# The LSTM cell summed and transposed by TensorE in place of VectorE

## The diff under test

The two products go to TensorE as stationary operands, in four tiles of 32 by 32; constants move through them: the first four columns of an identity for one product, half of them for the other. The results accumulate in PSUM, which gives the sum already transposed, and ScalarE reads it there. VectorE still adds the products for the next step, but its transpose of the cell is gone. The new matmuls stand behind the x part of the next gates and ahead of filler and side work; they also wait until ScalarE has read the output gate. The constants add 8 columns to one load.

```diff
-             ("wout_h", 128, 128), ("b_out", 128, 128), ("b_ih", 128, 512), ("b_hh", 128, 512), ("rowmask", 2, 4 * 32),
+             ("wout_h", 128, 128), ("b_out", 128, 128), ("turn", 128, 2 * B), ("b_ih", 128, 512), ("b_hh", 128, 512), ("rowmask", 2, 4 * 32),
...
+        cell = [ps[:, bank, 304:304 + B] for bank in GATES]
...
             if t + 1 < T:
                 l_gates_x(t + 1)
+            pe.wait_ge(l_o_ready, t + 1)
+            for part in range(2):
+                for j in range(4):
+                    rows = slice(32 * j, 32 * j + 32)
+                    mm = nc.tensor.matmul(cell[t % 2][rows], l_uv[rows, part, :], v["turn"][rows, cut(part, B)], start=part == 0, stop=part == 1)
+                    if part == j == 0:
+                        mm.wait_op(l_uv_ready, t + 1, GE)
+            mm.then_inc(l_ct_ready, 1)
             l_fill(SHORT.get(3 * t, 0) if pending(3 * t) else FILL_BEFORE)
...
-            nc.vector.transpose(l_ct[:, :], l_tt[:, 4, :]).wait_op(l_cell_ready, t + 1, GE).then_inc(l_ct_ready, 1)
...
-            nc.scalar.activation(l_tc[:, :], l_ct[:, 0:B], ACT.Tanh, scale=0.5).wait_op(l_ct_ready, t + 1, GE).then_inc(l_tc_ready, 1)
+            nc.scalar.activation(l_tc[:, :], cell[t % 2], ACT.Tanh, scale=0.5).wait_op(l_ct_ready, t + 1, GE).then_inc(l_tc_ready, 1)
...
+        "turn": np.concatenate([np.tile(np.eye(32, B, dtype=np.float32), (4, 1)), np.tile(np.float32(0.5) * np.eye(32, B, dtype=np.float32), (4, 1))], 1),
```

More of the change, by code:

```diff
@@ L729, in build @@
         l_uv = sb("l_uv", [128, 2, 32])
-        l_ct, l_ot = sb("l_ct", [128, 32]), sb("l_ot", [128, 32])
+        l_ot = sb("l_ot", [128, 32])
         l_tc = sb("l_tc", [128, B])
```

## What the kernel has to compute

```python
def attend(h):
    q = h @ Wq.T
    scores = jnp.einsum('bc,bsc->bs', q, context)
    alpha = jax.nn.softmax(scores, axis=-1)
    ctx = jnp.einsum('bs,bsc->bc', alpha, context)
    return jnp.tanh(jnp.concatenate([ctx, h], axis=-1) @ Wout.T + b_out)

def step(carry, x_t):
    h, c, attn = carry
    inp = jnp.concatenate([x_t, attn], axis=-1)
    gates = inp @ W_ih.T + b_ih + h @ W_hh.T + b_hh
    i, f, g, o = jnp.split(gates, 4, axis=-1)
    c = jax.nn.sigmoid(f) * c + jax.nn.sigmoid(i) * jnp.tanh(g)
    h = jax.nn.sigmoid(o) * jnp.tanh(c)
    out = attn_out = attend(h)
    return ((h, c, attn_out), out)
```

## Where the time went without the edit

| what | value |
|---|---|
| time, median of 3 | 497.1 us (496.35 to 497.83) |
| span of the profiled execution, slowest core | 495.9 us |
| TensorE matmul busy | 391.8 us (79%) |
| VectorE busy | 267.1 us (54%) |
| ScalarE busy | 162.1 us (33%) |
| `l_ct` transpose, L875, in the chain that ended last | 2% |
| `l_tc` tanh, L891, x64, mean | 207 ns |
| filler matmuls, L822, x222 | 55.8 us busy |

### One profiled run, no edit

The page is one execution under the profiler, slowest core; times in us unless marked ns, Lnnn a source line. Parts: engine busy times, 40 slices in busy tenths (PEclk is TensorE's granted clock), DMA queues, the critical chain, the costliest instruction groups (busy, mean ns, idle before and its releaser), DMA issues.

```text
span 495.9 us, 18273 instructions; the slowest of 8 cores (491.1 to 495.9 us)
## 1 busy us (share of the span) xinstructions
PE 391.8 (79%) x7780; PEld 264.3 (53%) x7780; DVE 267.1 (54%) x1057; ACT 162.1 (33%) x598; POOL 56.8 (11%) x183
## 2 busy tenths in 40 slices
PE   3477887797888888899989988886798856557897
PEld 2365455553544554566656554444687634344575
DVE  0321656647575566667765565664264456363554
ACT  2026343322434332323332233343215243262111
POOL 1550015240111010430012002000100000000000
PEclk9985999977899997869996679996579555995789
DMA  8200343333220000000000000000000000000000
GB/s 223 75 4 1 87 117 111 111 78 96 84 75 3 3 3 3 2 3 3 3 4 1 3 3 3 1 3 2 2 0 3 1 2 0 1 3 1 1 2 11
DMA packets 3825, 14.04 MB, mean 28 GB/s; under 512 B 544, under 2 KB 672, under 8 KB 3488
## 3 DMA queue, kind: packets, MB, share of 16 engines
q1 hardware_dynamic: 3744, 12.87, 9.3%
HBM read 12.73 MB, written 0.13 MB: 26 GB/s over the span
## 4 chain that ended last, share of the span: by engine, by line
PE 49%; DVE 25%; ACT 14%; issue 8%; DMA 2%; POOL 1%; POOLq 0%; SPq 0%; DVEq 0%
PE ps L828 5%; PE ps L822 5%; PE ps L839 4%; PE ps L859 4%; ACT l_p L893 4%; DVE l_uv L873 3%; DVE l_pt L882 3%; ACT l_tt L889 3%; PE ps L304 2%; DVE l_ct L875 2%; ACT l_tc L891 2%; DVE l_tt L874 2%; DVE l_nmax L880 2%; PE ps L1098 2%; DVE l_hm L878 2%
## 5 line engine op out<-in xcount | busy, mean ns | idle before, releaser
L822 PE MATMUL ps<-l_fill 128*128 128x384 bf16 x222 | 55.8, 369 | 0.8 <-ACT ln_r L186 0.4
L839 PE MATMUL ps<-l_cq,l_hm 128*4 128x64 f32 x512 | 20.2, 234 | 24.6 <-DVE l_hm L878 24.3
L893 ACT ACTIVATE l_p<-ps,l_nmax 128x65 f32<-128x65 f32 x64 | 20.4, 318 | 53.1 <-DVE l_nmax L880 52.9
L873 DVE SCALAR_TENSOR_TENSOR l_uv<-l_tt 128x64 f32<-128x64 f32 x64 | 16.3, 255 | 35.1 <-ACT l_tt L889 35.1
L896 ACT ACTIVATE l_y<-ps,l_rcp 128x32 f32<-128x32 f32 x64 | 18.5, 289 | 39.7 <-PE ps L859 38.1
L889 ACT ACTIVATE l_tt<-ps 128x96 f32<-128x96 f32 x64 | 16.1, 252 | 45.3 <-PE ps L828 45.1
L828 PE MATMUL ps<-pack_lstm,l_attn 128*4 128x128 f32 x504 | 27.6, 294 | 3.1 <-DVE l_attn L885 1.7
L822 PEld LDWEIGHTS ps<-l_fill 128*128 128x128 bf16 x222 | 19.8, 106 | 18.7 <-issue 10.7
L844 PE MATMUL ps<-pack_lstm,l_hm 128*32 128x128 f32 x512 | 29.4, 303 | 0.0
L814 PE MATMUL ps<-pack_lstm,xn 128*4 128x128 f32 x512 | 28.8, 302 | 0.3 <-DVE xn L193 0.3
L881 DVE TENSOR_TENSOR l_ch<-l_cw,ps 128x256 f32<-128x256 f32 x64 | 26.9, 421 | 3.0 <-PE ps L844 2.8
(11 more groups left out here) (393 smaller groups left out, 863.9 us busy)
## 6 DMA issues: line engine op xcount, KB each, us to landing
pack_moe<-in_moe SPq DMA_DIRECT2D x16, 433.0 KB, 3.7
pack_lstm<-in_lstm SPq DMA_DIRECT2D x1, 1634.5 KB, 15.0
pack_attn<-in_attn SPq DMA_DIRECT2D x1, 1048.5 KB, 8.5
pack_mid<-in_mid SPq DMA_DIRECT2D x2, 485.5 KB, 3.6
pack_mid<-in_mid SPq DMA_DIRECT2D x2, 485.0 KB, 3.7
pack_first<-in_first SPq DMA_DIRECT2D x1, 448.0 KB, 3.4
pack_ffn<-in_ffn SPq DMA_DIRECT2D x1, 402.5 KB, 9.1
out_x<-pack_first SPq DMA_DIRECT2D x1, 128.0 KB, 1.7
```

The lines of the kernel that those rows point to most:

```text
L822: nc.tensor.matmul(ps[:, SC, 128:128 + FILL], l_fill16[:, 0:128], l_fill16[:, 0:FILL], start=True, stop=True)
L839: mm = nc.tensor.matmul(score[32 * j:32 * j + B, 0:T], l_hm[:, cut(j, B)], l_cq[:, cut(j, T)], start=False, stop=True)
L873: nc.vector.scalar_tensor_tensor(l_uv[:, :, :], l_tt[:, 0:2, :], 1.0, l_tt[:, 2:5:2, :], ALU.add, ALU.mult).wait_op(l_tanh_ready, t + 1, G ...
L893: nc.scalar.activation(l_p[:, :], score, ACT.Exp, bias=l_nmax[:, :], accum_out=l_sum[:, :]).wait_op(l_max_ready, t + 1, GE).then_inc(l_exp ...
```

## Expected

One dependent chain of some 4.3 us a step, run 64 times, was taken as the bound. A shorter chain against later TensorE work, partly absorbed by idle time, gave +0.12 us a step, about 8 us more: 505 us, range 496 to 513.

## Measured

The edit cost 4.7% of the run time.

The changed kernel takes 521.1 us (518.7 to 521.5, 4 runs) against 497.5 us in the same comparison: a ratio of 1.0474, 95% interval 1.0432 to 1.0516. That is slower by about 23.6 us, nearly 0.37 us for each of the 64 steps, and above the top of the forecast range.

A forecast was written before the change was run, and what follows sets the result against it.

The forecast's parts named there:

- the sum for what a step loses: Per recurrence step, later TensorE work less absorbed idle time and chain gain: +0.12 us, 64 times, about 8 us more.
- The chain from products to tanh: Cell's products to tanh: 0.50 us becomes 0.43, saving about 0.07, perhaps 0.10; over 64 steps 4.5 to 6.5 us.
- TensorE's filler or side work starts about 0.6 us later: In TensorE's order, this work stands behind matmuls waiting for the products, so starts near 332.48, not 331.86, 0.6 us later.
- the issue of sixteen instructions: On TensorE each step, the new matmuls need about 0.2 us of issue, estimated from the attention context's sixteen.
- The other side, 491 us: Idle time before the scores swallows the shift, 0.1 us a step stays gained: about 491 us; chance of faster 0.14.

## Afterwards

### Why the prediction had the direction right and the size wrong

The prediction was 505 us with a range of 496 to 513; the kernel took 521.1 us, 23.6 us more than before. From the first h to the last it took 22.8 us more, the mean of the 8 cores, and all losses of steps below are of that kind. The step that failed is the sum for what a step loses: 0.12 us, 8 us in all. It was 0.23 us a step over the last 47 steps and 0.76 over the first 16, and there a term was missing from the sum: TensorE's waits for its own instructions.

The main cause is that the new matmuls wait for the cell's products, and that the fillers, masks and side work of other layers stand behind them in TensorE's order. Put alone into the kernel before, such a wait for the products made it slower by a ratio of 1.0232, with no matmul added and no stop of TensorE over 0.5 us. With part of the other work moved ahead of the new matmuls, the last 47 steps lost 0.6 us where the changed kernel loses 10.7; in a second run that also had the stream shifted, they lost 4.0.

The second cause, which was not foreseen, is in the first 16 steps, which lose 12.1 us: TensorE stops there, up to 2.3 us at a time and 5.0 us a core, until its next 256 instructions are loaded. With the whole stream shifted by 64 tiny matmuls the stops fell to 0.7 us a core, the loss of these steps to 3.7 us, and the ratio from 1.0474 to 1.0389.

- **The chain from products to tanh gets shorter by about 0.07 us, 0.10 with ScalarE's read: right, a little low.** In a step with filler it went from 0.50 to 0.43 us, and the tanh itself from 207 to 173 ns; from the end of the products to h it went from 0.91 to 0.80 us. The few steps with little work before the scores went from 4.27 us to between 4.15 and 4.20.
- **TensorE's filler or side work starts about 0.6 us later: right, a little low.** The fillers started 0.15 us before VectorE's product instruction (331.86 against 332.01) and now start 0.52 us after it (349.24 against 348.72), which is 0.67 later. Eight matmuls on constants, without the wait, left steps with filler at 4.27 us; a wait for the products without the matmuls took them to 4.33. Both together, in the changed kernel, exceed the gap of 0.48 us ahead of the scores and make 4.48.
- **A typical step loses 0.1 to 0.2 us, 0.12 on average, 8 us in all: the term that was too small.** Steps whose only other work is filler lost 0.21 us, those with the matmuls of the expert layers 0.23. The idle time ahead of the scores was averaged over all steps, but it can't be lent from a step with 0.95 us of it to one with 0.07, and both are among the steps of the kernel before. Taking for each step the fastest of the 8 cores, which leaves out most of the lower clock, the last 47 steps lost 7.3 us.
- **Missing: a longer stream has a price of its own.** The prediction priced the issue of sixteen instructions; the profile counts 16 matmuls and 16 weight loads more in each step. Eight matmuls a step on constants, with no wait and the old chain, made the kernel slower by a ratio of 1.0234, with stops on every core; the wait alone had none. The profile counts 62 packets on the instruction queue before and 70 after, 1.02 and 1.15 MB, for 1,024 more matmuls and as many weight loads: 128 bytes for each pair, so 256 instructions to a packet of 16,384 bytes. All 27 stops of the changed kernel stand where a new block of 256 begins, and end 1.2 to 1.6 us after its packet has landed. At the first of them the 256 instructions ahead ran in 2.5 us, where it had been about 5 before the change. The Trainium skill, "Runtime: NRT & Kernel Launch", section "Instruction fetch mechanics", says that blocks of 256 instructions are fetched while the engine executes the current one, and that crossing into the next is "mostly hidden". The trace agrees with the block; that the crossing is hidden holds before, with 0.1 us of stops a core, and not after.
- **Missing: the granted clock.** Time at 1.2 GHz in the recurrence rose from 63 to 95 us a core. On one core it stood at 0.50 from 70 to 72 and from 84 to 88 us, after stops of 1.6 us (from 66.2) and 2.2 us (from 77.5); the shifted stream, without these stops, had 1.00 there and 72 us at the lower level in all. The Trainium skill, "TensorE: Matmul & The Clock Gate", in "HAM oscillation — how this bites in real kernels", describes waits that take TensorE back to the half rate. The trace agrees for these two stops; on another core the clock stayed at 1.00 from 67.4 to 76 us, after a stop of 1.4 us.
- **The other side, 491 us, did not come**, as the idle time did not swallow the shift: the scores' matmuls have 0.1 us of it left, where they had 24.6.

What remains open: how much of these 22.8 us is the clock alone. The sum of each step's fastest core rose by 13.9 us, 6.6 in the first 16 steps and 7.3 in the rest; the other 8.9 differ between cores, and part of that is probably the clock, but it wasn't isolated. Both cures together (work ahead and shifted stream) gave a ratio of 1.0264, hardly better than the work ahead alone at 1.0278, with 77 us still at half clock. Nor was it settled what makes an instruction packet begin late. With the experts' weights transferred 15 steps later, a stop at 78 us was cut from 2.20 to 0.75 us on one core but stayed at the same instruction, and its packet began earlier and took 0.93 us, not 1.47; so those transfers lengthen the stop and do not make it.

### What to carry to other kernels

An operation moved onto an in-order engine brings its wait with it: cost it by what stands behind that wait, step by step, and not by the mean of the engine's idle time. If it must be there, put independent work ahead of it until the wait is used up; here two of four fillers ahead took a step from 4.48 to 4.16 us. Count the instructions too: sixteen small matmuls and their weight loads a step cost 2% even where nothing waited for them. If an engine stops among ready instructions, look at the packets of its instruction queue. The stops changed with 128 unused instructions, so a first measurement of such a change holds an accident of layout: here the ratio went from 1.0474 to 1.0389 by it, about 4 us.

### What the runs showed of the hardware that was not expected

- TensorE can stop for 0.6 to 2.3 us among ready matmuls, at the same instruction on up to all 8 cores, and a shift of the stream by 128 instructions removes most of these stops (5.0 to 0.7 us a core).
- Each of the 112 stops over 0.5 us in the eight kernels stands at a boundary of 256 instructions and ends 1.21 to 1.57 us after a packet of the instruction queue has landed. In the kernel with only the wait added no 256 instructions ran in less than 4.0 us, and none of its cores has such a stop; in the changed kernel those ahead of the stops ran in 2.5 to 3.5 us.
- Sixteen weight loads of 32x32 on four different tiles took 0.22 us in all, and ScalarE read the result 0.38 us after the start of their matmuls, as long as with sixteen matmuls whose weights have 128 rows and 4 columns.
- ScalarE's tanh of 128x4 took 173 ns from PSUM and 207 ns from SBUF.
